# Preparing the self attention in half slots, with both norms' scales taken at once

## The edit

`run_slots` now takes a step in the middle of a slot too, in a window of slots given for each generator: `attention_slot` became a generator that yields at its half on every engine. The preparation of batch 0 takes its first step after slot 19 and two steps in each of slots 20 to 31, that of batch 1 after slot 34 and two in each of slots 35 to 47. Its 11 steps on SyncE thus end in slot 24 (slot 29 before) and in slot 39 (slot 43 before); the stacking DMAs are steps 9 to 11. The scale of both norms together is `1 / sqrt(var * (1 + eps_rms) + eps_ln * eps_rms)`, taken on ScalarE in two operations from the variance; VectorE then makes the twice-normed rows `U` directly from `X`. The layer norm's own rows `Y`, which the later residual needs, come after that.

```diff
-START_SELF = [(20, 21), (34, 35)]
+START_SELF = [(19, 32), (34, 48)]
...
     for slot in slots:
-        attention_slot(slot)
-        for (first, twice), work in between:
+        halves = attention_slot(slot)
+        next(halves)
+        for (first, halves_until), work in between:
+            if first < slot < halves_until:
+                next(work, None)
+        run_all(halves)
+        for (first, _), work in between:
             if slot >= first:
                 next(work, None)
-                if slot < twice:
-                    next(work, None)
...
             # SyncE, attention_slot
+                yield
                 if slot not in MAX_IN:
                     return
...
             # ScalarE, prep_self
+                ts = tiles(b)
+                act.wait_ge(var_ready[N_SELF], b + 1)
+                link(nc.scalar.activation(sm[:, LOGV, ts], mv[:, ts, 1], ACT.Ln, bias=eps_both[:, 0:1], scale=1.0 + RMS_EPS))
+                nc.scalar.activation(sm[:, RMS, ts], sm[:, LOGV, ts], ACT.Exp, scale=-0.5).then_inc(rms_scale, 1)
+                yield
                 inv_sqrt(N_SELF, b, mv[:, :, 1], RSTD, eps_ln)
                 yield
-                yield
-                act.wait_ge(y_normed, b + 1)
-                rms_rows(R_SELF, b)
-                yield
                 rows_t(T_SELF, b, V("n1"))
                 yield
                 raw(0)
-                yield
                 raw(1)
+                yield
                 inv_rms(0)
...
             # TensorE, prep_self
-                for _ in range(4):
+                for _ in range(3):
                     yield
                 rows_t(T_SELF, b, U)
...
             # VectorE, prep_self
-                dve.wait_ge(rstd_ready[N_SELF], b + 1)
-                link(nc.vector.tensor_tensor(sm[:, VAR2, ts], mv[:, ts, 1], sm[:, RSTD, ts], ALU.mult))
-                nc.vector.tensor_tensor(sm[:, VAR2, ts], sm[:, VAR2, ts], sm[:, RSTD, ts], ALU.mult)\
-                    .then_inc(var_ready[R_SELF], 1)
-                normalise(N_SELF, b).then_inc(y_normed, 1)
-                yield
-                yield
-                yield
-                yield
+
+                dve.wait_ge(rms_scale, b + 1)
+                rows_scaled(U, b, RMS).then_inc(rows_ready[T_SELF], 1)
+                yield
+                yield
+                yield
+                normalise(N_SELF, b)
                 yield
```

More of the change, by code:

```diff
@@ L68 @@
 CROSS0, SELF, CROSS1 = range(3)
-N_CROSS0, N_SELF, R_SELF, R_FFN0, N_CROSS1, N_FFN1 = range(6)
+N_CROSS0, N_SELF, R_FFN0, N_CROSS1, N_FFN1 = range(5)
 T_CROSS0, T_SELF, T_FFN0, T_CROSS1, T_FFN1 = range(5)
@@ L212, in build @@
         eps_rms = sb("eps_rms", [P, 1])
+        eps_both = sb("eps_both", [P, 1])
         msk = sb("msk", [P, B, TB, SC], BF16)
@@ L312, in build @@
         stacked3 = sems("stacked3", N_SPLITS)
-        var_ready = sems("var_ready", 6)
-        rstd_ready = sems("rstd_ready", 6)
-        y_normed = sem("y_normed")
+        var_ready = sems("var_ready", 5)
+        rstd_ready = sems("rstd_ready", 5)
+        rms_scale = sem("rms_scale")
         rows_ready = sems("rows_ready", 5)
@@ L433, in run_ffn0 @@
                     outputs(1, t)
-                attention_slot(LAST_SLOTS[t])
+                run_all(attention_slot(LAST_SLOTS[t]))
         GATE_STAGES, QUERY_STAGES = (5, 8), (4, 7, 9, 10)
@@ L526, in prep_self @@
                     yield
-                sp.wait_ge(pool_fills, FILL_KS1)
                 stack_dmas(sp, SP_SELF + 2 * b, (0,))
@@ L555, in _ @@
             for slot in LAST_SLOTS[:TB]:
-                attention_slot(slot)
+                run_all(attention_slot(slot))
             run_slots(LAST_SLOTS[TB:], attention_slot, [(START_CROSS1, prep_cross1(1))])
@@ L628, in inv_sqrt @@
                 act.wait_ge(var_ready[stage], b + 1)
+                if stage == N_SELF:
+                    act.wait_ge(rms_scale, b + 1)
                 link(nc.scalar.activation(sm[:, LOGV, ts], src[:, ts], ACT.Ln, bias=eps[:, 0:1]))
@@ L639, in rms_rows @@
                     last = nc.scalar.activation(U[:, t, :], Y[:, t, :], ACT.Identity, scale=sm[:, RMS, t:t + 1])
-                last.then_inc(rows_ready[T_SELF if stage == R_SELF else T_FFN0], 1)
+                last.then_inc(rows_ready[T_FFN0], 1)
             def rows_t(stage, b, scale=None):
@@ L678, in attention_slot @@
                     N, hh = T_IN[slot]
+                    half = len(t_jobs(N // ITEMS)) // 2
                     if N >= 2 and hh == 0:
@@ L683, in attention_slot @@
                     for k, (j, rows, q0, at) in enumerate(t_jobs(N // ITEMS)):
+                        if k == half:
+                            yield
                         tj = t_index(N, hh, k)
@@ L687, in attention_slot @@
                                              bank(T_BANKS[tj % 2], rows, S - q0, q0), ACT.Exp).then_inc(probs, 1)
+                else:
+                    yield
                 if slot in MAX_IN:
@@ L741, in prep_self @@
                 raw(0)
+                raw(1)
                 yield
-                raw(1)
                 inv_rms(0)
@@ L748, in prep_self @@
                 hi_part(SP_SELF + 2 * b)
+                yield
+                hi_part(SP_SELF + 2 * b + 1)
                 act.wait_ge(v_mm, b + 1)
@@ L751, in prep_self @@
                                      bank(SIDE[1]).rearrange("p (t h d) -> p t h d", t=TB, h=H), ACT.Copy).then_inc(v_ready, 1)
-                yield
-                hi_part(SP_SELF + 2 * b + 1)
-                yield
                 yield
@@ L993, in attention_slot @@
                 n_t = len(t_jobs(T_IN[slot][0] // ITEMS)) if slot in T_IN else 0
-                for k in range(max(n_s, n_t, 2)):
+                n = max(n_s, n_t, 2)
+                for k in range(n):
+                    if k == n // 2:
+                        yield
                     if k < n_s:
@@ L1247, in statistics, with rows_scaled @@
                 return last
+            def rows_scaled(to, b, scale):
+                for t in range(TB * b, TB * b + TB):
+                    last = nc.vector.tensor_scalar(to[:, t, :], X[:, t, :], mv[:, t, 0:1], sm[:, scale, t:t + 1],
+                                                   ALU.subtract, ALU.mult)
+                return last
             def normalise(stage, b):
                 dve.wait_ge(rstd_ready[stage], b + 1)
[L1252 to L1255, removed]
+                return rows_scaled(Y, b, RSTD)
             def split(k, rows=P, n=S):
@@ L1267, in reduce @@
             def reduce(N, hh):
-                for k, (ts, w) in enumerate(s_jobs(N // ITEMS)):
+                jobs = s_jobs(N // ITEMS)
+                for k, (ts, w) in enumerate(jobs):
+                    if k == len(jobs) // 2:
+                        yield
                     sj = s_index(N, hh, k)
@@ L1301, in attention_slot @@
                     N, hh = S_IN[slot]
-                    reduce(N, hh)
+                    yield from reduce(N, hh)
                     if hh == 3:
                         split_max(N)
+                else:
+                    yield
                 if slot in OUT_IN:
@@ L1501, in _ @@
             nc.vector.memset(eps_ln[:, :], LN_EPS)
+            nc.vector.memset(eps_both[:, :], LN_EPS * RMS_EPS)
             nc.vector.memset(eps_rms[:, :], RMS_EPS).then_inc(eps_set, 1)
```

## What the kernel has to compute

```python
x = x + _L0_xattn_ref(_layernorm(x), ctx_1024, ctx_1024, masks, Wq, bq, Wk, bk, Wv, bv)
x = x + _L0_ffn_ref(_layernorm(x), n1_w, ...)
...
# in _L0_ffn_ref: causal self attention first
h = _rms(x, n1_w)                     # of the layer-normed x
q = _rms(heads(wq), qn_w)             # heads(w): h @ w.T, 16 heads of 8
k = _rms(heads(wk), kn_w)
v = heads(wv)
attn = jax.nn.softmax(where(causal, q @ k.T * HD ** -0.5, -inf))
x = x + (attn @ v) @ wo.T
# then a mixture of four experts; layer 1: cross attention with 4 key heads, mixture of 8 experts
```

## The kernel as it stood

| What | Value |
|---|---|
| Time, median of 3 runs | 414.49 us (413.71 to 416.52) |
| The profiled execution: its time, its span | 415.27 us, 413.5 us |
| Busy share: TensorE, VectorE, ScalarE | 81%, 56%, 52% |
| Chain that ended last: TensorE, VectorE, ScalarE, DMA, SyncE's queue | 55%, 15%, 10%, 8%, 7% |
| Granted TensorE clock, 108-116, 116-124, 124-132, 132-140, 140-150 us | 0.99, 0.50, 0.66, 0.55, 0.85 |
| TensorE busy in the same stretches | 5.52, 1.17, 5.83, 6.49, 8.86 us |

### One profiled run, no edit

How to read it: one execution, slowest core, us unless ns; L and a number is a source line. 1 busy time by engine, 2 the same in 40 slices (tenths; PEclk the granted TensorE clock), 3 DMA queues, 4 the chain that set the end, 5 groups by cost and what they waited for, 6 DMA issues and landing times.

```text
span 413.5 us, 6132 instructions
## 1 busy us (share of the span) xinstructions
PE 335.6 (81%) x2232; PEld 177.8 (43%) x2244; DVE 231.6 (56%) x708; ACT 215.9 (52%) x447; POOL 19.6 (5%) x18
## 2 busy tenths in 40 slices
PE   4375999979817979599988886998986989899696
PEld 1253555533303444155544323473373333433464
DVE  6957555662507669277766403037168666761651
ACT  3140666668701486366656737618513777686521
POOL 8700000000000000000010001000000000000000
PEclk9866899999966599799999999999996899999889
DMA  6334223000330004300000000000210300000000
GB/s 211 91 88 126 74 74 120 17 4 1 102 129 0 1 3 132 100 4 1 3 2 2 4 2 0 0 2 0 76 40 2 94 26 2 3 4 0 0 27 25
DMA packets 17031, 16.42 MB, mean 40 GB/s; under 512 B 2557, under 2 KB 16234, under 8 KB 17002
## 3 DMA queue, kind: packets, MB, share of 16 engines
q1 hardware_dynamic: 17002, 16.04, 12.7%
HBM read 4.78 MB, written 0.52 MB: 13 GB/s over the span
## 4 chain that ended last, share of the span: by engine, by line
PE 55%; DVE 15%; ACT 10%; DMA 8%; SPq 7%; issue 5%; ACTq 0%
PE PS L978 10%; PE PS L955 8%; SPq L401 7%; PE PS L924 6%; DMA QA<-nrows 5%; DVE nmax L1272 4%; PE PS L1104 4%; PE PS L1122 3%; PE PS L957 3%; ACT PR L686 3%; PE PS L1100 3%; PE PS L988 2%; PE PS L1176 2%; PE PS L1132 2%; PE PS L885 2%
## 5 line engine op out<-in xcount | busy, mean ns | idle before, releaser
L1272 DVE TENSOR_REDUCE nmax<-PS 128x2 f32<-128x308 f32 (+4 forms) x256 | 113.2, 479 | 75.5 <-PE PS L928 38.7
L686 ACT ACTIVATE PR<-PS 96x512 f32<-96x512 f32 (+4 forms) x256 | 121.8, 513 | 57.6 <-PE PS L959 32.6
L924 PE MATMUL PS<-KS,QA 96*128 96x154 bf16 (+4 forms) x256 | 66.5, 289 | 16.8 <-issue 9.0
L955 PE MATMUL PS<-QA,KS 128*96 128x512 bf16 (+4 forms) x180 | 59.3, 333 | 13.7 <-DMA QA<-nrows 8.4
L924 PEld LDWEIGHTS PS<-KS,QA 96*128 96x128 bf16 x256 | 26.4, 104 | 52.8 <-DVE nmax L1272 24.1
L955 PEld LDWEIGHTS PS<-QA,KS 128*128 128x128 bf16 (+1 forms) x192 | 20.8, 108 | 32.9 <-ACT PR L686 14.6
L978 PE MATMUL PS<-PR,V 96*9 96x512 f32 x256 | 34.3, 609 | 0.6 <-ACT PR L686 0.6
L928 PE MATMUL PS<-causal_b,ident_b 128*128 128x128 bf16 x128 | 30.2, 237 | 0.0
L959 PE MATMUL PS<-causal_tb,ident_b 128*128 128x128 bf16 x128 | 28.1, 221 | 2.4 <-DMA QA<-nrows 1.1
L676 ACT ACTIVATE O<-PS 128x512 f32<-128x512 f32 x24 | 14.2, 594 | 26.4 <-PE PS L978 26.1
L955 PE MATMUL PS<-QA,K 128*96 128x512 bf16 x64 | 25.4, 415 | 2.8 <-ACT PR L686 1.4
(11 more groups left out here) (162 smaller groups left out, 460.1 us busy)
## 6 DMA issues: line engine op xcount, KB each, us to landing
QA<-parts SPq DMA_DIRECT2D x54, 128.0 KB
wl<-in_late SPq DMA_DIRECT2D x4, 665.5 KB, 4.1
KS<-parts SPq DMA_DIRECT2D x18, 128.0 KB
KS<-parts SPq DMA_DIRECT2D x9, 77.0 KB
cst<-in_consts SPq DMA_DIRECT2D x1, 552.0 KB, 5.6
X<-in_x SPq DMA_DIRECT2D x2, 256.0 KB, 4.7
out_x<-X SPq DMA_DIRECT2D x2, 256.0 KB, 2.3
QA<-nrows SPq DMA_DIRECT2D x24, 12.0 KB
```

The lines of the kernel that those rows point to most:

```text
L686: nc.scalar.activation(PRv[0:rows, N % 2, hh, at:at + S - q0], bank(T_BANKS[tj % 2], rows, S - q0, q0), ACT.Exp).then_inc(probs, 1)
L924: last = mm(bank(bk, P, w, w * i), q, keys, start=True, stop=layer == CROSS1)
L955: last = mm(bank(bk, rows, S - q0, q0), keys, QAv[0:P, b, h, q0:S], start=True, stop=layer == CROSS1)
L1272: nc.vector.tensor_reduce(nmax[:, N % 2, at:at + len(ts)], PS[:, S_BANKS[sj % 3], 0:w * len(ts)].rearrange("p (t k) -> p t k", k=w), AX.X, ...
```

## Timing with the edit

Run time went up by 1.0%.

The changed kernel takes 419.1 us (417.94 to 419.53, 4 runs) against 414.5 us before: a ratio of 1.0101, 95% interval 1.0066 to 1.0136. The profiled execution took 417.94 us with a span of 416.2 us, 2.7 us more than the profiled one of before.

A forecast was written before the change was run, and what follows sets the result against it. The prediction took the kernel, where the change acts, as bound by the hand-over to self attention, not by an engine. Sum: 414.5 - 2.5 (batch 0) - 2.5 (batch 1) = 409.5 us, range 403 to 415.5.

The forecast's parts named there:

- The new wait: In slot 28, TensorE waits 7 to 8 us for the last cross item's max rows, issued behind the 18 copies.
- The query's split: In batch 0's preparation, the second query part is split some 8 us earlier, near 100 us; before, at 107.97.
- the copies' issue: On SyncE, issuing batch 0's copies takes 8.3 us after the query's split, to about 108 us.
- the landing: The last cross item's max rows land 3 to 4 us after the copies are issued, near 112 us.
- The slots behind the wait: Slot 28 to the self scores takes 8.2 us, ending near 120.3 us: a gain of 2.5 us, not 9.
- the way to the other side: Engines block in halved slots, slot 28's wait halves the clock: 4 us more per preparation, about 417 us; slower 0.09.
- Batch 1: Its preparation leaves crowded slots 39 to 43 for 34 to 39, where ScalarE is idle: about 2.5 us gained.
- The wait for max rows behind its copies: In batch 1's preparation, this 4.6 us wait passes to the item before, about as long.
- The shorter norms: In the preparation, two dropped norm steps, counted only within the split some 8 us earlier, with no size of their own.

## Review

### Why the prediction was wrong

**What made the kernel slower.** The half steps send the self attention's 18 copies out before the max rows of the last cross item, so that SyncE issues these rows last, 6.35 us after they are ready (110.48 and 104.13 us). TensorE waits 8.07 us for them, and then works through the cross attention's last slots at half clock. With the key copies put behind these rows, and nothing else changed, the kernel took 409.8 us instead of 419.1.

**The new wait: right in kind, its end mis-sized.** The prediction said that the rows would fall behind the copies and that TensorE would wait 7 to 8 us in slot 28, the first slot that needs them; it waited 8.07. That the length came out is luck: both ends came 3.2 to 3.3 us later than said, the rows at 115.27 us instead of 112, TensorE at 107.24 instead of 104. The rows' end is the one that sets slot 28. The query's split came at 100.13 us, 7.8 us earlier than before, as said. But the copies' issue ended 10.3 us behind it, at 110.44, and not 8.3 us, near 108: the prediction took a copy that the chain of waits shows at 115.64 for the last, while SyncE issued key copies until 118.34, 10.4 us behind the split of before at 107.97. The rest is the landing, 4.79 us instead of 3 to 4.

TensorE's own delay was hidden in this wait. In the changed kernel it stood 3.21 us for the twice-normed rows `U` and 1.26 for the split maxima; with whole slots throughout it came to slot 28 at 103.50 us and had no wait for `U`. In the kernel with the key copies behind the rows, where nothing hides it, it came to slot 28 at 112.05, and that kernel was no faster than the one with whole slots (409.8 and 410.3 us).

That the rows land late fits what the Trainium skill says ("DMA: Bandwidth & Descriptors", Queues, rings and completion order): each DMA engine takes the descriptors of one issuing queue in the order of issue. The trace agrees: 4.79 us behind the copies, 2.2 to 2.3 us for the same DMA in later, quiet slots (186 to 235 us).

**The slots behind the wait: the step that failed.** The prediction took 8.2 us from slot 28 to the first score of the self attention, as before, and so a gain of 2.5 us. It took 12.3 us: the granted clock was 0.50 from 116 to 124 us, after TensorE had stood idle for 8 us. With that wait filled by 34 matmuls whose results nobody reads, the same stretch took 8.2 us again, at a clock of 1.00. The prediction had a halved clock behind this wait only as the way to the other side, at 417 us, with a chance of 0.09 for slower. It should have been in the sum: the kernel before already showed clocks of 0.50 to 0.66 in and behind a 9 us wait. There the low clock lay on slots in which VectorE was the busier engine or as busy (5.79 and 6.89 of 8 us, TensorE 5.83 and 6.49); after the change it lay on slots in which TensorE was busy all the time. That it cost less there was not tested by itself. It fits that the time from the first self score to the end of the span is 288.6 us both in the changed kernel and in the one with whole slots throughout, though the clock of the latter was 0.50 from 116 to 132 us (in the other executions it is 287.7 to 290.7). Together, the 3.3 us of the later rows and the 4.1 us of the clock turn a start of the self scores at 120.3 us into one at 127.65. With the 2.5 us that batch 1 did not give, that is about the 9.6 us between the forecast 409.5 and the measured 419.1 us.

The Trainium skill ("TensorE: Matmul & The Clock Gate", Part 1: The HAM clock gate) says that the slow clock is the default and that activity releases it; the filled wait, which kept the clock at 1.00, agrees.

**Batch 1: wrong.** The prediction gave 2.5 us to the preparation's move into emptier slots, a term that it did not work out and that no run shows. With half steps for batch 1 alone the kernel took 410.30 us, with none 410.32. The wait for max rows behind its copies did pass to the item before, as said: longest 3.8 us, 4.6 before.

**The shorter norms: not priced by themselves.** The prediction counted the dropped steps only as a part of the earlier split. With whole slots throughout, what is left of the change takes 410.32 us, 4.5 us less than the 414.81 of the kernel before beside it: the copies end earlier (first self score at 118.92 us, before 122.83), and the max rows stay ahead of them. How much of it is due to the joined norms and how much to the first step taken one slot earlier was not separated.

So the parts of the change are worth about -4.5 us for the norms and the start, about 0 for batch 1, and about +9 to +10 us for batch 0's half steps.

### What to carry to other kernels

When a preparation is drawn ahead, list what else its engine issues in program order in the slots that it now occupies: with 18 copies of 128 KB ahead of one 12 KB transfer the kernel took 419.1 us, with nine of them put behind it 409.8. Price a moved wait together with the work behind it: an 8 us idle time ahead of TensorE-bound slots cost 4.1 us more in clock here. Measure a change that bundles two ideas in parts; here one part gave 4.5 us and the other took 9.

### What was not expected of the hardware

The clock also fell at an idle time much shorter than 8 us, and not every time. Of the four profiled executions with the 3.21 us wait for `U` (one each of the changed kernel, of those with the key copies behind the rows and with the filled wait, and of the one with half steps for batch 0 alone), three had a clock of 0.71 to 0.79 in 90 to 100 us, and one, the changed kernel's, had 1.00. The three profiled executions without this wait (before; half steps for batch 1 alone; none) all had 1.00. In the kernel with the key copies behind the rows, whose clock fell, TensorE came to slot 28 at 112.1 us instead of 107.2; 0.65 us of it was there before the clock fell (`U` transposed at 86.57 and 85.92). Why one execution of four kept its clock stays open.
